# Attention values and sums issued in groups of 2, 4, 2, 4, 4, 4 blocks instead of 2, in a fused attention and mixture-of-experts layer

### What does this kernel compute?

```python
xn = layernorm(x)                      # x: (16, 2048, 1024)
q, k, v = xn @ Wq.T + bq, xn @ Wk.T + bk, xn @ Wv.T + bv    # 16 heads of 64
q, k = rope(q) * scale, rope(k)
attn = softmax(causal_mask(q @ k.T))
attn_out = (attn @ v) @ Wo.T + bo
w = softmax(xn @ gate_w + gate_b); w = w * (w >= 0.1); w = w / w.sum(-1)
ffn = sum(w[:, e] * (xn @ expert_w[e] + expert_b[e]) for e in range(8))
out = x + attn_out + ffn
```

### What was edited?

Values and sums of several slots are issued together: groups of 2, 4, 2, 4, 4, 4 slots for each pair of heads (20 slots), where all groups were of 2. A group's values and sums are issued after the first scores of the next group, as before. Scores and fill keep their order between them. To hold the exponentials longer, five slots are kept, three in `Z`, one in `XT` and one in the first half of `sqb`. The x tiles loaded ahead move: tile 0 no longer goes into `XS`; tiles 0 to 7 go into keys that are done with, each one pair of heads later.

```diff
+def slot_groups():
+    sizes = (2, 4, 2, 4, 4, 4)
+    starts = []
+    for dc in range(NP):
+        a = dc * sum(sizes)
+        for n in sizes:
+            starts.append((a, n))
+            a += n
+    return starts
...
+    def pt_pair(m, kp):
+        i = m % 5
+        buf, o = (Z, i * 2048) if i < 3 else (XT, 0) if i == 3 else (sqb, 0)
+        return buf[:, o + kp * 1024:o + kp * 1024 + 1024]
+
     def pt(m, kp, h):
-        o = ((m % 3) * 4 + kp * 2 + h) * 512
-        return Z[:, o:o + 512]
+        return pt_pair(m, kp)[:, h * 512:(h + 1) * 512]
...
-        if tt == 0:
-            return XS[:, 0:1024]
-        src = kTf if tt <= NP else vhf
-        return src[:, (tt - 1) % NP * 1024:((tt - 1) % NP + 1) * 1024]
+        src = kTf if tt < NP else vhf
+        return src[:, tt % NP * 1024:(tt % NP + 1) * 1024]
...
             scores(s, 0, 0)
-            for j in range(NSLOT // 2):
-                m = 2 * j
-                fill = two_groups(s, j)
-                if m > 0:
-                    values(s, m - 2)
-                    values(s, m - 1)
-                scores(s, m, 1)
-                for _ in range(8):
-                    next(fill)
-                scores(s, m + 1, 0)
-                scores(s, m + 1, 1)
-                for _ in range(8):
-                    next(fill)
-                if m + 2 < NSLOT:
-                    scores(s, m + 2, 0)
-            values(s, NSLOT - 2)
-            values(s, NSLOT - 1)
+            held = (0, 0)
+            for first, n in slot_groups():
+                for m in range(held[0], held[0] + held[1]):
+                    values(s, m)
+                held = (first, n)
+                for m in range(first, first + n):
+                    if m > first:
+                        scores(s, m, 0)
+                    scores(s, m, 1)
+                    if m % 2 == 0:
+                        fill = two_groups(s, m // 2)
+                    for _ in range(8):
+                        next(fill)
+                if first + n < NSLOT:
+                    scores(s, first + n, 0)
+            for m in range(held[0], held[0] + held[1]):
+                values(s, m)
...
+                    if s == 0 and (icol, e, tt) == (1, 3, 9):
+                        moments(1, NP - 1)
...
-            if s == 0:
-                x_load(1, 0)
...
-                        x_load(1, dc)
+                        x_load(1, dc - 1)
...
-                x_load(1, 8)
+                x_load(1, NP - 1)
...
-                for tt in range(9, NT):
+                for tt in range(NP, NT):
                     x_load(1, tt)
-                y.wait_ge(s_xn, NT + NP + 1)
+                y.wait_ge(s_xn, NT + NP)
```

More of the change, by code:

```diff
@@ L33, in moment_slot @@
 def moment_slot(m):
-    return m // 20 if m % 20 == 16 else None
+    return m // 20 - 1 if m % 20 == 16 and m >= 20 else None
+def slot_groups():
[7 more added lines that the diff above has]
+    return starts
 def slot_list():
@@ L665, in mask @@
                 v.wait_ge(s_ex, 2 * (s * NSLOT + m) + kp + 1)
-                o = ((m % 3) * 4 + kp * 2) * 512
-                blk = Z[:, o:o + 1024].rearrange("p (h c) -> p h c", h=2)[:, :, off:off + 128]
+                blk = pt_pair(m, kp).rearrange("p (h c) -> p h c", h=2)[:, :, off:off + 128]
                 v.tensor_tensor(blk, blk, tri[:, :].rearrange("p (h c) -> p h c", h=2),
```

### What did one profiled run look like?

The page is one execution under the profiler, slowest core; times in us unless marked ns, Lnnn a source line. Parts: engine busy times, 40 slices in busy tenths (PEclk is TensorE's granted clock), DMA queues, the critical chain, the costliest instruction groups (busy, mean ns, idle before and its releaser), DMA issues.

```text
span 1821.7 us, 39438 instructions; the slowest of 8 cores (1802.2 to 1821.7 us)
## 1 busy us (share of the span) xinstructions
PE 1751.6 (96%) x14492; PEld 806.6 (44%) x14578; DVE 827.6 (45%) x1477; ACT 908.1 (50%) x1554; POOL 189.8 (10%) x186
## 2 busy tenths in 40 slices
PE   4999999999999999999999999999999998999999
PEld 2444444444444444445444344444444444444444
DVE  5677434444344334643216773334333343344443
ACT  4422487777877781004311335787777876700000
POOL 0366200000000000000005660000000000000000
PEclk9999999999999999999999999999999999999999
DMA  9545502121226425253624544122111264152133
GB/s 255 94 91 116 162 6 47 34 48 37 49 48 164 94 49 133 42 93 79 176 109 96 109 94 127 26 37 37 25 37 37 49 132 92 34 141 47 25 97 134
DMA packets 105015, 150.44 MB, mean 83 GB/s; under 512 B 58880, under 2 KB 59136, under 8 KB 98176
## 3 DMA queue, kind: packets, MB, share of 16 engines
q1 hardware_dynamic: 97056, 97.18, 19.3%
q0 software_dynamic: 7776, 50.74, 16.6%
HBM read 156.07 MB, written 25.30 MB: 100 GB/s over the span
## 4 chain that ended last, share of the span: by engine, by line
PE 87%; issue 4%; DVE 3%; DMA 2%; SPq 1%; POOL 1%; ACT 1%; another core or an unknown queue 0%; DVEq 0%; POOLq 0%; ACTq 0%
PE P L383 31%; PE P L363 23%; PE P L476 9%; PE P L412 6%; PE P L432 6%; PE P L315 6%; PE P L440 3%; DVE s_R L617 2%; DMA s_kT<-s_R 1%; SPq L1071 1%; DMA s_gws<-gw 1%; PE P L358 1%; PE P L338 1%; PE P L300 1%; DVE s_st L556 0%
## 5 line engine op out<-in xcount | busy, mean ns | idle before, releaser
L918 ACT ACTIVATE s_Z<-P,s_negm 128x512 bf16<-128x512 f32 (+3 forms) x1280 | 698.6, 625 | 207.4 <-PE P L412 202.7
L617 DVE SCALAR_TENSOR_TENSOR s_R<-P,s_wcol,s_R 128x512 f32<-128x512 f32 x512 | 369.4, 748 | 562.0 <-PE P L383 380.7
L383 PE MATMUL P<-s_w,s_xnT 64*128 64x512 bf16 x5120 | 611.3, 378 | 13.0 <-DVE s_R L617 12.3
L383 PEld LDWEIGHTS P<-s_w,s_xnT 64*128 64x128 bf16 x5120 | 264.3, 94 | 273.7 <-issue 61.0
L363 PE MATMUL P<-s_w,s_xnT 128*128 128x512 bf16 x1504 | 332.3, 379 | 4.0 <-DVE s_R L617 2.4
L476 PE MATMUL P<-s_xnT,s_w 128*128 128x512 bf16 x1002 | 225.0, 379 | 6.1 <-DVE s_R L728 3.6
L363 PEld LDWEIGHTS P<-s_w,s_xnT 128*128 128x128 bf16 x1536 | 149.3, 98 | 183.1 <-issue 6.1
L412 PE MATMUL P<-s_qo,s_kT 64*128 64x512 bf16 (+3 forms) x1280 | 201.7, 347 | 6.8 <-ACT s_Z L918 3.0
L432 PE MATMUL P<-s_Z,s_vh 128*32 128x512 bf16 (+3 forms) x2560 | 180.0, 351 | 4.5 <-issue 4.5
L939 POOL DMA_DIRECT2D s_w<-wex x36 | 19.2, 533 | 1329.9 <-PE P L383 981.5
L476 PEld LDWEIGHTS P<-s_xnT,s_w 128*128 128x128 bf16 x1024 | 97.4, 98 | 131.7 <-issue 19.1
(11 more groups left out here) (92 smaller groups left out, 829.9 us busy)
## 6 DMA issues: line engine op xcount, KB each, us to landing
s_w<-wex POOLq DMA_DIRECT2D x36, 1024.0 KB, 9.4
s_R<-x SPq DMA_DIRECT2D x64, 256.0 KB, 5.1
s_kT<-x SPq DMA_DIRECT2D x16, 512.0 KB, 5.7
s_w<-wqk POOLq DMA_DIRECT2D x8, 1024.0 KB, 10.7
s_kT<-s_R SPq DMA_DIRECT2D x128, 64.0 KB, 2.0
s_qo<-s_R SPq DMA_DIRECT2D x128, 64.0 KB, 2.1
s_XS<-rec SPq DMA_DIRECT2D x32, 256.0 KB, 4.2
part<-s_R SPq DMA_DIRECT2D x32, 256.0 KB, 4.2
```

The source lines that it names most:

```text
L383: return t.matmul(P[tt % 2][:, 0:512], xnT[lo:lo + 64, fc * L + tt * 128: fc * L + (tt + 1) * 128], W[ld % 2][lo:lo + 64, fc * 512:(fc + 1 ...
L617: v.scalar_tensor_tensor(a, bank[:, 0:512], wcol[:, tt * 8 + e: tt * 8 + e + 1], a, op0=ALU.mult, op1=ALU.add).then_inc(s_ac, 1)
L918: a = sc.activation(pt(m, kp, h)[:, off:512], P[2 + kp * 2 + h][:, off:512], AF.Exp, bias=negm[:, c:c + 1])
```

### How fast was the old version?

| what | value |
|---|---|
| median of three runs | 1810.46 us |
| the profiled execution, span of its slowest core | 1821.7 us |
| TensorE busy | 1751.6 us (96%) |
| ScalarE busy | 908.1 us (50%) |
| VectorE busy | 827.6 us (45%) |
| in the first attention stage, 225 to 713 us (488 us): TensorE, ScalarE, VectorE busy | 478.66, 365.02, 203.68 us |
| in the second, 1105 to 1595 us (490 us) | 475.10, 370.61, 185.85 us |

### Did it help?

Run time went up by 3.5%.

The kernel after took 1873.41 us (median of four runs, 1873.35 to 1874.38); the kernel before, 1811.89 us over its four (1810.46 over the first three). The ratio is 1.0347, 95% interval 1.0333 to 1.0361: slower by 61.5 us. The forecast was 1885 us, 1862 to 1902. Executions in which the cores of one die ran at a lower granted clock are left out of every comparison here.

The account below looks back on a forecast made before the run. The prediction took TensorE to bound both attention stages: +88 us of idle waiting for evictions, less 14 us of spared tile-shape changes, made +74 us, 1885 us, range 1862 to 1902.

Parts of the forecast that it names:

- TensorE bounds the stage, it hardly waits, and the change removes only changes of tile shape: Both attention stages: TensorE bounds them, its costliest recorded wait there is 12.3 us in all, and no product is removed.
- A group of four spares one round trip of tile shapes, 0.21 us: Entering and leaving values and sums cost about 0.10 and 0.12 us; one such trip spared in 64 groups: -14 us.
- In the middle, the fill waits for the eviction: 1.38 us: Middle of each group of four: without values, TensorE idles 1.38 us until both banks are evicted; 64 times, +88 us.
- The wait for the exponentials lies inside the same gap and adds nothing: Middle of each group of four: second scores wait 0.6 us for ScalarE, overlapping the eviction wait, so adding nothing.
- Nothing gives any of it back: The +88 us of middle waits lies on TensorE's own path, and nothing behind it gives it back.
- The sum: Whole kernel: 88 - 14 = +74 us, giving 1885 us; chance of slower 0.93.
- The moved x tiles and buffers: x tiles loaded ahead, at their new places: forecast, together with the tail, as worth about zero.

### Why was the prediction right on the side and 12 us too high?

**Main cause.** The values and sums in the middle of four slots were what covered the eviction of the two expert tiles. TensorE needs both of their banks free before it can start the next expert products (the fill). With the values and sums moved to the group's end, TensorE stands idle for about 1.5 us (1.46 to 1.52), 64 times, until VectorE has emptied both banks, and then does the moved work as well. With evictions cut to a quarter of their columns 51 us of it vanished on the shortest core (1863.9 to 1813.0 us), while the groups' ends stayed as they were; with all groups set back to two, and the rest of the change kept, the time was that of the kernel before (1816.6 against 1816.3 us on the same chip, ratio 1.001, 0.9995 to 1.0024).

**TensorE bounds the stage, it hardly waits, and the change removes only changes of tile shape.** Right but for "hardly waits", of which more below. Its busy time did not move (1751.6 us and 1754.7), while the span of the slowest profiled core went from 1821.7 to 1872.8 us.

**A group of four spares one round trip of tile shapes, 0.21 us.** It agrees with what the traces give. In the changed kernel two fills with no values between them start 2.16 us apart (into slots 9 and 17), with the values of two full slots 3.67 us, and with those of four 4.98 us, and none of these three changed with short evictions. So the first two slots' values add 1.51 us and the next two 1.31: the round trip is the difference, 0.20 us. The kernels with both evictions and exponentials short give 0.21 us, though no run had it as its only difference. The Trainium skill says in "TensorEngine Tiling (Array Packing)", section Key Properties, that changing the tiling mode drains TensorE; the trace agrees, with 0.10 us on the way from 64-row tiles into 32-column tiles and 0.12 us on the way back.

**In the middle, the fill waits for the eviction: 1.38 us.** Right in kind, somewhat small. The start of the eviction (0.34 us after the fill's end) and its length (1.41 us) were read rightly; the hand-over to TensorE was put at 0.06 us, for which no row stood, and is 0.14 us (514.13 to 514.27 us in the kernel after). That makes 1.46 us in the one middle of a head pair whose scores are two full blocks. In the other three the scores have a masked block of 384 columns and cover 0.05 us less: 1.52 us. Together it is 6.05 us a head pair, +97 us in 16, not +88.

**The wait for the exponentials lies inside the same gap and adds nothing.** Right, and it is the reading that the list of waits argues against: it puts 33 us down to ScalarE and 42 to VectorE. With exponentials of half the columns the time stayed (1876.2 us against 1873.4), and the waits for the eviction grew from 41.9 to 84.4 us.

**Nothing gives any of it back.** This is the step that failed. The forecast took every pair of slots of the kernel before as free of waits, because only 12.3 us of waits for the eviction were recorded there; by the distances between fills, evictions cost it 22 us. The 48 window ends with values of diagonal blocks (shorter, as masked columns are left out) did not cover the eviction. With evictions cut short in the kernel before, their fills came 3.20 to 3.25 us apart where they had come 3.61 or 3.62 us, and the time fell from 1816.3 to 1789.4 us. In the changed kernel the values of four slots stand there, and that wait of 0.36 to 0.42 us is gone: 48 x 0.38 = -18 us. This is why a group of four of full blocks cost 1.31 us at its end, and one that ended on the diagonal only 0.87 to 0.94 us.

**The sum.** 97 - 14 - 18 = +65 us, where the distances give +63.5 us and the medians of the slowest core differ by 61.5 us. Waits of 0.02 us in full gaps of the kernel before, gone as well, make about 1 us of the rest; the last 2 us are of the size by which stalls lengthen the slowest cores (in the two profiles the distances beyond their medians add up to 5 to 19 us a core before, and to 2 to 7 after). Of the error of 12 us the missing term makes 18, the small wait takes back 9, and the rest, 3 us, are these last pieces. Two errors of opposite sign are in it, so that it came as near as it did is in part luck. The moved x tiles and buffers were worth about zero, as forecast: the run with all groups back at two shows it.

### What carries over to other kernels?

Work that stands between two users of a buffer may be what hides the emptying of it: before moving it, write down for each gap how long the emptying takes (start delay, length, hand-over) and what is left to cover it, and give the buffers a second pair, or spread the work evenly, if it isn't enough (neither was tried here). Do this for every kind of gap, the short ones at the ends of windows too, because a wait that is already there is credited when the change removes it. Read such waits from distances between starts: the list of waits showed 42 us for the eviction where 97 us were lost, and put another 33 us down to an engine that was not the cause, which a run that shortened its work told.

### What did the runs show of the hardware that had not been expected?

Two evictions of 128 x 128 took 0.61 us where two of 128 x 512 took 1.41; a single one 0.346 and 0.748. The second starts 0.27 and 0.67 us after the first, so by these two widths a column costs about 1.04 ns and an eviction 0.13 us beside its columns, and a quarter of the columns was 0.4 of the time. The Trainium skill gives in "Perfetto Trace Analysis", section Optimizing Scalar/DVE Operations, about 125 ns of data access for each instruction of VectorE on PSUM, and the trace agrees.

Where the eviction ended last, the fill started 0.14 to 0.16 us after its end, with long evictions (kernels before and after) and with short ones alike.

Cores of one execution differ by stalls at a few places. In the kernel before, core 4, VectorE issued nothing from 594.08 to 601.93 us. Its next eviction was due at about 598.5, so some 3.5 us of this are the stall. ScalarE, too, began nothing in the 3.14 us up to 602.05, and both engines went on at the same moment. The chain of waits has it as

```profile
593.34 0.74 DVE s_R L617
594.08 7.84 another core or an unknown queue
601.93 0.01 DVEq L606
```

TensorE was without matmuls from about 600.2 to 603.6 us. By stretches (us, busy time of each engine, granted clock, DMA share, GB/s) its granted clock fell, and was back at 1.00 in the last of them:

```profile
594.00:602.00 8.00, 6.22 (x70) 2.60 (x66) 0.08 (x1) 3.91 (x7) 0.00 (x0) 1.00 0.38 14
602.00:604.00 2.00, 0.39 (x3) 0.17 (x5) 1.66 (x3) 1.95 (x4) 0.00 (x0) 0.75 0.74 144
604.00:606.00 2.00, 2.00 (x12) 0.84 (x10) 0.29 (x1) 0.26 (x1) 0.00 (x0) 0.50 1.12 208
606.00:608.00 2.00, 2.00 (x20) 0.97 (x18) 0.00 (x0) 0.92 (x3) 0.00 (x0) 0.90 1.03 181
608.00:612.00 4.00, 3.87 (x52) 1.85 (x48) 2.59 (x5) 3.16 (x7) 0.00 (x0) 1.00 0.92 178
```

0.50 is 1.2 GHz, full speed 2.4. The granted clock fell so near 605 us on five of the eight cores of this execution, near 1268 us on three, and near 1505 us, about the place of the first in the second sequence, on two. Such stalls make up most of the difference between the cores of the kernel after with short evictions, 1813.0 to 1831.9 us long. They blur a single time by some ten microseconds; distances between the same two slots, as medians over 16 head pairs, are free of them. What holds the engines there was not settled.
